# Two-layer cross-attention and expert kernel: spare rows of the first layer's scatter buffer zeroed by scatters, and its TensorE program reordered

### What does this kernel compute?

```python
def _L0_ffn_ref(X, routing_W, expert_bias, sW1, sb1, sW2, sb2, rW1, rb1, rW2, rb2):
    E = 8
    K = 2
    B, T, d = X.shape
    shared = jax.nn.silu(X @ sW1 + sb1) @ sW2 + sb2
    logits = jnp.einsum('btd,ed->bte', X, routing_W) + expert_bias
    activation = jnp.sqrt(jax.nn.softplus(logits))
    top_vals, top_idx = jax.lax.top_k(activation, K)
    combine = jnp.sum(jax.nn.one_hot(top_idx, E, dtype=X.dtype) * top_vals[..., None], axis=-2)
    Xf = X.reshape(-1, d)
    cf = combine.reshape(-1, E)
    hdn = jax.nn.silu(jnp.einsum('nd,edh->enh', Xf, rW1) + rb1[:, None, :])
    y = jnp.einsum('enh,ehd->end', hdn, rW2) + rb2[:, None, :]
    routed = jnp.einsum('ne,end->nd', cf, y).reshape(B, T, d)
    return shared + routed
...
    x = x + _L0_xattn_ref(ctx_1024, _layernorm(x, axis=-1), L0_xattn_conv_w, L0_xattn_conv_b, 512, 512, 4)
    x = x + _L0_ffn_ref(_layernorm(x, axis=-1), ...)
    x = x + _L1_xattn_ref(_layernorm(x, axis=-1), ctx_1024, ctx_1024, ...)
    x = x + _L1_ffn_ref(_layernorm(x, axis=-1), ...)
```

### What does the change do?

- The plain transfers that write zeros over the scatter buffer are gone. VectorE works out, behind `choose`, the numbers of the rows that no token takes (exactly 8 times 128 in each group), and GpSimd sends eight more indirect transfers of zeros to them after each group's rows. The slots are loaded when these have landed, too.
- Only one pair of heads, not two, is folded ahead of the scores of group 0. ScalarE's copies of the experts' biases move behind these scores.
- The shared expert of group 0 is split: quads 0 and 1 run before the scores of group 1, quad 2 behind them, and quad 3 after the ranks of group 1. For this the turned rows of group 1 get buffers of their own, in the memory of the key and value weights.
- GpSimd's setting of constants moves ahead of its first weight loads.

```diff
-            sp.dma_start(rows_of[0], zeros.to_broadcast([P, LS, XW])).then_inc(s["zeroed0"], 16)
...
-                sp.dma_start(rows_of[1][:, k * j:k * j + k, :], zeros.to_broadcast([P, k, XW])).then_inc(s["zeroed1"], 16)
...
+                sp.wait_ge(s["l_sz"], 16 * E * (g + 1))
...
             def send_rows(g):
 
-                po.wait_ge(s[f"zeroed{g}"], 16 * (1, PAIRS)[g])
                 po.wait_ge(s["rout"], g + 1)
...
+                po.wait_ge(s["l_zr"], g + 1)
+                for z in range(E):
+                    po.indirect_dma_start(
+                        XS, bass.IndirectOffsetOnAxis(ap=zslot[:, g, z:z + 1], axis=0),
+                        zero4[:, :], None).then_inc(s["l_sz"], 16)
...
             keys_values(0)
-            fold(0)
+            fold(0, False)
+            scores(0)
+            keys_values(1)
+            keys_values(2)
+            ranks(0)
             fold(1, False)
-            scores(0)
-            keys_values(2)
-            keys_values(3)
-            ranks(0)
-            fold(2, False)
-            for j in range(3, PAIRS):
+            for j in range(2, PAIRS):
                 fold(j)
-            shared(0)
+            shared(0, 1)
             scores(1)
+            shared(2)
             ranks(1)
+            shared(3)
             routed(0)
-            shared(1)
+            shared(4, 5, 6, 7)
             routed(1)
             meet()
...
                 ve.sem_inc(s["rout"], 1)
+
+                count, upto, free = (ta[:, E * k:E * k + E] for k in range(3))
+                past = wk12[:, 0:E * E].rearrange("p (z e) -> p z e", e=E)
+                nc.vector.tensor_copy(count, tc_[:, cols_:2 * cols_].rearrange("p (e t) -> p e t", e=E)[:, :, n - 1])
+                ve.drain()
+                nc.vector.tensor_tensor_scan(upto, ones8[:, :], count, 0.0, ALU.mult, ALU.add)
+                ve.drain()
+                tt(upto, upto, count, ALU.subtract)
+                ve.drain()
+                stt(free, te[:, :], float(P), upto, ALU.mult, ALU.subtract)
+                ve.drain()
+                tt(past, bc(freeno[:, :], E), rep(free, E), ALU.is_ge)
+                ve.drain()
+                tt(past, past, rep(count, E), ALU.mult)
+                ve.drain()
+                nc.vector.tensor_reduce(upto, past, AX.X, ALU.add)
+                ve.drain()
+                stt(zslot[:, g, :], upto, float(LS * P * g), freeno[:, :], ALU.add, ALU.add).then_inc(s["l_zr"], 1)
```

More of the change, by code:

```diff
@@ L137, in build @@
         slots, slots_y = (sb(n, [P, 2, TILES], I32) for n in ("slots", "slots_y"))
+        zslot = sb("zslot", [P, LG, E], I32)
+        freeno = sb("freeno", [P, E])
         slot, slot_y = ([v[:, k, :] for k in range(2)] for v in (slots, slots_y))
@@ L172, in build @@
         xT4 = sb("xT4", [P, LQ, DC, QN], stack=s1)
-        b2_raw = [[convw_sb[r:r + 1, :, :, :].rearrange("p k c n -> p (k c) n"), CT[r:r + 1, 0:1, :]] for r in (0, 32)]
+        xTq = [xT4[:, q, :, :] for q in range(LQ)] + [v[:, k, :].rearrange("p (c n) -> p c n", c=DC) for v in (wk_sb, wv_sb) for k in range(2)]
+        b2_raw = [[convw_sb[r:r + 1, :, :, :].rearrange("p k c n -> p (k c) n"), CT[r:r + 1, 0:1, :]] for r in (32, 64)]
         sw1_sb = sb("sw1_sb", [P, DC, H0], stack=s1)
@@ L243, in build @@
         VD = nc.dram_tensor("vw_dram", [NB, P, PAIRS, D], F32).ap()
-        names = """consts ctx_in u_in x_in0 x_in1 x_in2 x_in3 s_in0 s_in1 s_in2 s_in3 wq_in kvo_in w_in0 w_in1 w_in2 w_in3 w_hi w_lop w_lod cols_in rest_in cw_in l1_in zeroed0 zeroed1
+        names = """consts ctx_in u_in x_in0 x_in1 x_in2 x_in3 s_in0 s_in1 s_in2 s_in3 wq_in kvo_in w_in0 w_in1 w_in2 w_in3 w_hi w_lop w_lod cols_in rest_in cw_in l1_in
             u_norm q_cs
@@ L249, in build @@
             b2_in b2_hi b2_lo b2_zero sw_in rw_in
-            l_sa l_sb l_sc2 l_nr l_tp l_xa l_xd l_lg l_lt l_tn l_ev l_su l_hs l_sy l_xu
+            l_zr l_sa l_sb l_sc2 l_sz l_nr l_tp l_xa l_xd l_lg l_lt l_tn l_ev l_su l_hs l_sy l_xu
             f_tp f_xt f_h f_hs f_y f_ys
@@ L303, in _ @@
             x_rows(1)
-            zeros = zero4[:, :].rearrange("p (a d) -> p a d", a=1)
-            rows_of = [XS[LS * P * g:LS * P * (g + 1), :].rearrange("(p r) d -> p r d", p=P) for g in range(LG)]
-            k = LS // PAIRS
             sp.wait_ge(s["kvo_in"], 16 * 3)
@@ L474, in _ @@
             po.sem_inc(s["consts"], 1)
[L476 to L484, removed]
             for k in range(2):
@@ L497, in _ @@
                     allow_small_or_imprecise_dtypes=True)
+            po.iota(freeno[:, :], pattern=[[P, E]], base=0, channel_multiplier=1,
+                    allow_small_or_imprecise_dtypes=True)
             po.iota(slotno[:, :], pattern=[[1, SM]], base=0, channel_multiplier=0,
@@ L508, in _ @@
             po.sem_inc(s["consts"], 1)
+            po.memset(b2p[:, :, :].bitcast(F32), 0.0)
+            po.drain()
+            po.sem_inc(s["b2_zero"], 1)
+            po.wait_ge(s["s_in1"], 16 * 4)
+            po.dma_start(wq_sb, wq.rearrange("(c p) n -> p c n", p=P)).then_inc(s["wq_in"], 16)
+            po.wait_ge(s["x_in0"], 16)
+            for dst, src in ((wk_sb, wk), (wv_sb, wv)):
+                po.dma_start(dst, src.rearrange("(c p) n -> p c n", p=P)).then_inc(s["kvo_in"], 16)
+            po.dma_start(wo_sb, wo.rearrange("(j p) n -> p j n", p=P)).then_inc(s["kvo_in"], 16)
             def after(n):
@@ L767, in scores @@
                 if g == 0:
-                    pe.wait_ge(s["k_sb"], 2)
-                    pe.wait_ge(s["v_sb"], 2)
-                    pe.wait_ge(s["st_sb"], 8)
+                    pe.wait_ge(s["k_sb"], 1)
+                    pe.wait_ge(s["v_sb"], 1)
+                    pe.wait_ge(s["st_sb"], 4)
                 rows_t(q0)
@@ L779, in scores @@
                     elif q == LQ + 1:
-                        pe.wait_ge(s["l_ev"], 2 * LQ)
+                        pe.wait_ge(s["l_ev"], 4)
                     for c in range(DC):
-                        last = mm(bank[3 + 2 * (q % 2)][0:E, :], roT[0][:, c, :], xT4[:, q % LQ, c, :], c == 0, c == DC - 1)
+                        last = mm(bank[3 + 2 * (q % 2)][0:E, :], roT[0][:, c, :], xTq[q][:, c, :], c == 0, c == DC - 1)
                     last.then_inc(s["l_lg"], 1)
@@ L804, in shared_up @@
                 for c in range(DC):
-                    last = mm(bank[2 + q % 2], sw1_sb[:, c, :], xT4[:, q % LQ, c, :], c == 0, c == DC - 1)
+                    last = mm(bank[2 + q % 2], sw1_sb[:, c, :], xTq[q][:, c, :], c == 0, c == DC - 1)
                 last.then_inc(s["l_su"], 1)
@@ L819, in shared_down, with shared @@
                 last.then_inc(s["l_sy"], 1)
[L821 to L826, removed]
+            def shared(*quads):
+                shared_up(quads[0])
+                for q in quads:
+                    if q + 1 in quads:
                         shared_up(q + 1)
@@ L1197, in scores @@
                     ac.wait_ge(s["l_tp"], q + 1)
-                    if q >= LQ:
-                        ac.wait_ge(s["l_su"], q - LQ + 1)
-                    act(xT4[:, q % LQ, 0, :], bank[q % 2 ^ 1], ACT.Copy).then_inc(s["l_xa"], 1)
+                    act(xTq[q][:, 0, :], bank[q % 2 ^ 1], ACT.Copy).then_inc(s["l_xa"], 1)
                     if q > q0:
@@ L1210, in softplus, with shared @@
                 act(sp_e[:, :, :], sp_e[:, :, :], ACT.Ln, bias=1.0).then_inc(s["spd"], 1)
-            def shared(g):
+            def shared(*quads):
                 def silu(q):
@@ L1218, in silu @@
                     act(hsh[q % 2], bank[2 + q % 2], ACT.Silu, bias=b1c[:, E:E9]).then_inc(s["l_hs"], 1)
[L1220 to L1223, removed]
+                silu(quads[0])
+                for q in quads:
+                    if q + 1 in quads:
                         silu(q + 1)
                     ac.wait_ge(s["l_sy"], q + 1)
-                    if g:
+                    if q >= LQ:
                         ac.wait_ge(s["l_xu"], q - LQ + 1)
@@ L1229, in shared @@
                         ac.wait_ge(s["st_out00"], 16 * len(range(0, PAIRS, DEEP)))
-                    for h, k in enumerate((6, (5, 4)[g])):
+                    for h, k in enumerate((6, (5, 4)[q // LQ])):
                         act(ysh[q % LQ][:, 512 * h:512 * h + 512], bank[k], ACT.Copy).then_inc(s["l_ev"], 1)
@@ L1268, in _ @@
             keys_values(0)
-            fold(0)
-            fold(1, False)
+            fold(0, False)
+            scores(0)
+            keys_values(1)
+            keys_values(2)
             ac.wait_ge(s["b2_in"], 16 * 4)
             ac.wait_ge(s["b2_zero"], 1)
-            for raw, r_ in zip(b2_raw, (0, 32)):
+            for raw, r_ in zip(b2_raw, (32, 64)):
                 for v, (n0, n1) in zip(raw, ((0, E), (E, E9))):
@@ L1276, in _ @@
             last.then_inc(s["b2_hi"], 1)
-            scores(0)
-            keys_values(2)
-            keys_values(3)
             softplus(0)
-            fold(2, False)
```

(16 more changed lines are left out.)

### Where does the old version spend its time?

One profiled execution on the slowest core, in us unless ns is written; L12 is line 12 of the kernel. 1 busy time (PEld: TensorE's weight loads), 2 busy tenths in 40 slices (PEclk: granted clock), 3 DMA queues, 4 the chain that ended last, 5 costly groups with the idle time before them and its releaser, 6 DMA issues.

```text
span 1135.6 us, 17728 instructions
## 1 busy us (share of the span) xinstructions
PE 863.1 (76%) x4677; PEld 720.7 (63%) x4678; DVE 583.1 (51%) x1332; ACT 380.6 (34%) x806; POOL 454.7 (40%) x360
## 2 busy tenths in 40 slices
PE   3987735798978796979585763179999999999350
PEld 2645515686766686878444761169898989898240
DVE  5578252344556898989648836623333333333010
ACT  1466422364653333334122313123333333333010
POOL 2105426307735586836006684630000000388526
PEclk9799866799988898989797976589999999999775
DMA  7999814557973041410301127122222222377725
GB/s 242 309 279 319 273 62 153 165 173 172 227 183 78 11 116 28 102 15 1 111 1 62 65 86 237 52 85 65 65 63 67 64 64 68 86 133 130 169 58 97
DMA packets 121889, 134.38 MB, mean 118 GB/s; under 512 B 11319, under 2 KB 115692, under 8 KB 120812
## 3 DMA queue, kind: packets, MB, share of 16 engines
q1 hardware_dynamic: 95656, 95.69, 27.6%
q0 software_dynamic: 25664, 38.03, 15.8%
q10 hardware_dynamic: 518, 0.04, 0.0%
HBM read 72.48 MB, written 61.24 MB: 118 GB/s over the span
## 4 chain that ended last, share of the span: by engine, by line
PE 29%; POOL 14%; DVE 8%; issue 6%; DVEq 2%; DMA 1%; another core or an unknown queue 1%; ACT 1%; SPq 0%; POOLq 0%; ACTq 0%
PE psum L953 12%; POOL X L603 9%; PE psum L660 9%; PE psum L1042 2%; POOL xs_dram L581 2%; POOL pr L575 2%; PE psum L962 2%; PE psum L1023 2%; PE psum L941 1%; POOL X L543 1%; PE psum L902 1%; DVE sm L1871 1%; DVEq L1872 1%; DVE ta L1480 1%
## 5 line engine op out<-in xcount | busy, mean ns | idle before, releaser
L603 POOL DMA_INDIRECT X<-ys_dram,slots_y x64 | 99.0, 1547 | 276.0 <-DMA ys_dram<-B 257.1
L1803 DVE TENSOR_TENSOR B<-psum,B 128x384 f32<-128x384 f32 x80 | 44.6, 558 | 236.4 <-PE psum L953 202.7
L543 POOL DMA_INDIRECT X<-yl_dram,slots_y x64 | 101.6, 1587 | 64.4 <-DMA yl_dram<-fy 41.7
L953 PE MATMUL psum<-w13h,xTh 128*128 x320 | 117.6, 367 | 9.6 <-DVE xTl L1815 6.7
L660 PE MATMUL psum<-w_sb,B 128*128 x480 | 118.6, 384 | 1.6 <-ACT B L1354 1.6
L953 PE MATMUL psum<-w13l,xTh 128*128 x320 | 109.3, 341 | 0.0
L953 PE MATMUL psum<-w13h,xTl 128*128 x320 | 109.3, 341 | 0.0
L518 POOL DMA_INDIRECT xs_dram<-N,slots x64 | 64.2, 1002 | 111.1 <-DVEq L1690 74.4
L575 POOL TENSOR_TENSOR pr<-pr,sm 128x1024 f32<-128x1024 f32 x32 | 64.5, 2016 | 75.6 <-DVE sm L1873 75.5
L660 PEld LDWEIGHTS psum<-w_sb,B 128*128 128x128 f32 x480 | 85.7, 192 | 11.2 <-issue 2.7
L953 PEld LDWEIGHTS psum<-w13h,xTh 128*128 128x128 f32 x320 | 61.4, 192 | 31.3 <-issue 31.2
(11 more groups left out here) (254 smaller groups left out, 1934.5 us busy)
## 6 DMA issues: line engine op xcount, KB each, us to landing
fx<-xs_dram SPq DMA_DIRECT2D x80, 130.0 KB
B<-xs_dram SPq DMA_DIRECT2D x80, 130.0 KB
yl_dram<-fy SPq DMA_DIRECT2D x80, 128.0 KB
ys_dram<-B SPq DMA_DIRECT2D x80, 128.0 KB
w13l<-in_L_ffn_W_dram SPq DMA_DIRECT2D x8, 768.0 KB, 8.0
xs_dram<-zero SPq DMA_DIRECT2D x1, 5200.0 KB, 28.4
xs_dram<-zero SPq DMA_DIRECT2D x8, 650.0 KB
X<-in_x_dram SPq DMA_DIRECT2D x4, 1024.0 KB, 11.0
```

The lines of the kernel that those rows point to most:

```text
L543: po.indirect_dma_start(X[:, t, :], None, YL[b // 2], bass.IndirectOffsetOnAxis(ap=slot_y[k][:, t:t + 1], axis=0), compute_op=ALU.add).the ...
L603: po.indirect_dma_start(X[:, t, :], None, YS[g], bass.IndirectOffsetOnAxis(ap=slot_y[k][:, t:t + 1], axis=0), compute_op=ALU.add).then_inc ...
L953: last = nc.tensor.matmul(bank[2 + 2 * half + b][:, 0:H1], a[b][:, c, :], w, start=c == i == 0, stop=c == DC - 1 and i == 2)
L1803: tt(hs[b], bank[4 + b][:, 0:H1], hs[b], ALU.mult).then_inc(s["e_hg"], 1)
```

### What were the times without the change?

| what | us |
|---|---|
| median of 3 runs | 1124.41 |
| the profiled execution, its own time | 1137.4 |
| the profiled execution, span of its records | 1135.6 |
| TensorE busy | 863.1 (76%) |
| VectorE busy | 583.1 (51%) |
| GpSimd busy | 454.7 (40%) |
| ScalarE busy | 380.6 (34%) |

### Did it help?

New time over old: 1.0104, so slower.

The changed kernel takes 1138.15 us (median of 26 executions, 1130.34 to 1147.64), the kernel before beside it 1126.61 us (26 executions, 1118.59 to 1135.79). The ratio is 1.0104 with a 95% interval of 1.0077 to 1.0130: slower by about 1%. Medians of the kernel before differ from chip to chip by more than half a per cent (1126.61 here, 1117.79 beside four of the experiments), so between chips only ratios are compared. The ratios leave disturbed executions out and the medians do not, so the quotient of two medians can differ from the ratio given by some tenths of a per cent.

The account below looks back on a forecast made before the run. One chain bounds the first layer: folding's end, group 0's shared expert, group 1's scores, VectorE's choice, routed slots. Slots some 17 us earlier, less about 5 us for slower slots, net 12 to 15 us: 1111 us, between 1099 and 1123.

Parts of the forecast that it names:

- The first slot some 17 us earlier: First layer: group 0's routed slots, beginning at 168.7 us, should begin some 17 us earlier, with group 0's rows there.
- 9.7 of two quads: Shared expert of group 0: two of four quads moved behind group 1's scores, 9.7 us then running beside VectorE's choice.
- 2 of one pair: Folding ahead of the first scores: one pair of heads less, counted at 2 us.
- The stall of 8.1 us goes with the zeros: TensorE behind the folding: 8.1 us lost to staging copies waiting for stores beside 10.4 MB of zeros; the change removes it.
- Ten us more of scatters beside the slots cost about 5 us: Slots run at half speed while group 1 is scattered, 100 against 201 matmuls in 30 us; 10 us more cost about 5.
- What follows shifts along unchanged.: Everything after the first layer's gain: moves earlier with it unchanged, keeping the net gain of 12 to 15 us.
- The named way to a slower end: Group 0's scatters with zeros hold the first slot in place; each group's longer half-speed stretch costs 5 us unpaid, about 1130.
- The scatters' own time: GpSimd: group 0's scatters start about 5 us earlier; eight more at 0.96 + 0.30 us each add 10 us.

### Why was the prediction wrong?

The prediction was a gain of 12 to 15 us (1111 us, at most 1123), and the kernel became slower by 1.04% [0.77, 1.30], to 1138.15 us against 1126.61 us.

**The main cause is the sixteen added scatters of zeros.** With them alone, in the old order and with the 10.4 MB of plain zeros gone, the kernel took 1.0137 times the time of before [1.0093, 1.0181]. With the new order alone, and the plain zeros kept, it took 0.9979 times [0.9950, 1.0008]. The product, 1.0116, is the measured change within its interval. With each of the sixteen sent twice it took 1.0306 times [1.0234, 1.0379], so that sixteen more cost another 2.0% (1.0306 / 1.0104). The traces show where: the routed slots of group 0 run slowly as long as GpSimd scatters group 1 beside them, and 40 slots take 79 to 81 us without added scatters, 89 to 93 with eight more a group, and 100 with sixteen more. The clearest pair is the new order with plain zeros against the new order with the added scatters, those of group 0 held back until TensorE had made the ranks (the counts that give group 1's tokens their rows). On one chip the median rose by 12.4 us, from 1116.67 to 1129.03 us, and in the traces these 40 slots took 11.7 us longer (81.0 to 92.7 us).

The sum of the prediction had two terms, and both failed: 17 us gained by an earlier first slot, where the new order alone brought 0.2% (about 2 us), and 5 us given back to the added scatters, where these alone cost 1.37% (about 15 us).

Point by point:

- *The first slot some 17 us earlier.* It came 3.6 us earlier (168.7 to 165.1 us in the traces). Up to the scores of group 1 the size was nearly right: it gave 20 us (8.1 of the stall, 9.7 of two quads, 2 of one pair), and they came 16.4 us earlier, the stall having fallen from 8.13 to 3.90 us only. The new row numbers cost VectorE 2.0 us, where 3 were counted (from the choice's end to the first slot 3.4 instead of 1.4 us). What was left out is that the eight scatters of group 0, moved to 140 to 150 us, then stand beside the ranks of group 1: the ranks' matmul is recorded at 142.1 us, and VectorE gets its result at 153.05, after 10.80 us. With the zeros sent behind the ranks instead, that wait was 1.44 us, and the first slot came at 153.9 us. Not every result beside the zeros is held so: in the old order with the added scatters, the ranks' copy waited 0.20 us while zeros were sent.
- *The stall of 8.1 us goes with the zeros*, since the copies into the staging buffers wait for stores that share the transfers' time with them. That wait was misread. By the trace's semaphore records the last copies' two buffers had been stored out by 98.7 and 101.1 us, and the copies began at 115.39 us, right behind TensorE's signals (115.37 and 115.44) of matmuls recorded as ended at 107.54 and 108.40 us, while group 0's rows were scattered. So this too was a late result of TensorE. In the new order the stall was 3.90 us without the plain zeros and 4.48 us with them. In the old order it was 0.69 us without them and 5.6 to 8.4 us in three traces with them, so that a part of the zeros in it is not ruled out.
- *Ten us more of scatters beside the slots cost about 5 us.* This term was mis-sized: group 0's slots became 9.1 us longer (80.2 to 89.3 us). The size came from a stretch, 190 to 220 us, in which the slots looked half as fast as later, but which left out the slots' first 20 us, with 46 matmuls only. From 170 us to the last scatter the kernel before has 132 matmuls in 45.0 us, 2.9 a microsecond against 6.7 in 220 to 250 us, so 44% of the later speed; that alone would have made the 5 us 5.6. The greater error is that the speed does not stay there: with the added scatters the same 132 take 53.6 us, so that the 8.6 us more beside scatters brought no matmul more, and with twice as many the rate is 1.3 a microsecond (70 in 54 us).
- *A gain at the first slot is a gain at the end.* ("What follows shifts along unchanged.") Beside scatters the slots did not stay unchanged. Sending the zeros behind the ranks brought the first slot 11.1 us forward, but the 40 slots then took 92.7 instead of 89.3 us, the second layer started 4.3 us earlier in the traces, and the time went from 1.0104 to 1.0082 only. With the new order alone the shift does reach the second layer in the traces, in full against the first trace of the kernel before (first slot 168.7 to 153.4 us, second layer 337.6 to 322.8), for 9.8 of 15.1 us against the one from the same chip. That the time changed by 0.2% only (0.9950 to 1.0008) belongs to the next point.
- *The trace stood for the time.* It did not, for the kernel before. Its traced execution took 1137.4 us, 11 us over the median of the executions beside the changed kernel; in two more traces the same difference was 11 and 14 us. Traced executions of the changed kernel and of the order alone lay within 1.5 us of their medians. The added scatters in the old order show what this hides: 1132.9 us traced against 1131.95 us for the kernel before traced on the same chip, and yet 1.37% in time. A gain of 12 to 15 us was thus read from an execution that was itself 11 us too long, and what the new order removes in the trace seems to be, for the greater part, what an untraced execution of the kernel before does not have. That is argued from the totals alone: where in the program an untraced execution is shorter, no record shows, and it stays open. Some of it may stand behind the first layer, where the three traces of the kernel before take 797.6 to 798.5 us and those of the five other kernels 792.8 to 796.3.
- *The named way to a slower end* was that group 0's scatters and zeros hold the first slot where it was, and that the longer slow stretch then costs 5 us unpaid, 1130 us in all. It had the right culprit and the right sign. The link was another: the slots did not wait for the zeros to land, but VectorE waited for a result of TensorE while the zeros were sent. And the unpaid cost was 9 us.
- *The scatters' own time* was right: 10 us a group (140.39 to 150.20, 209.74 to 219.63 us), and the rows of group 0 started 6.2 us earlier, where 5 were expected.

That the added scatters cost the time, and cost it in the slots beside them, is shown by adding them, putting plain zeros in their place and moving them; that they held the ranks' result is shown for the changed kernel's order alone. What in the chip makes a scatter do this is not settled. A kernel with no zeroing of either kind was not tried, so the price of the plain zeros by themselves is not known.

### What carries over to other kernels?

Price an indirect transfer by what the other engines lose while it is sent, not by its own 1.27 us: here sixteen of them, off the chain by their own time, cost 1.4% when they replaced 10.4 MB of plain transfers, though they carry only 2 MB. Before a gain is read from a trace, hold the traced execution's own time against the median, and trust no gain that is smaller than the gap between them. When two parts of a change work against each other, time each alone: here the two ratios multiplied to that of the whole (1.0116 against 1.0104), and showed which part cost the time.

### What did the runs show of the hardware that was not expected?

**Results of TensorE arrive late while scatters are sent.** The trace records each update of a semaphore beside the end of the instruction that makes it. Before 340 us, updates by ScalarE and VectorE come within 0.4 us of the recorded end. Of TensorE's some come much later, 34 in the kernel before and 38 in the kernel after by more than 0.5 us, and only while GpSimd sends scatters or within some 3 us behind them; none does while it sends the 32 indirect gathers of group 0's results (257 to 324 us before, 262 to 328 after). Around the zeros of group 0 in the kernel after, and at the stall behind the folding in the kernel before (read from the trace's semaphore records; us):

```
result of TensorE          recorded end   update seen   later by
after: shared expert, quad 2     141.62        150.20        8.6
after: ranks of group 1          142.30        153.02       10.7
after: shared expert, quad 3     144.07        153.08        9.0
before: folding, last results    107.54        115.37        7.8
                                 108.40        115.44        7.0
```

The first of them comes at the very end of the last scatter of zeros (150.20 us). Full DMA engines are not the reason there: at 140 to 150 us transfers take 30% of their time. The records cannot tell whether the signal was late or the matmul itself. The Trainium skill, "Perfetto Trace Analysis", section "Tensor Engine Instruction (MATMUL, LD_WEIGHTS)", says that TensorE's end time is an estimate from the instruction's size and not observed. The trace agrees in so far as these ends and their updates lie up to 10.7 us apart; no run here shows which of the two is the true end.

**Small operations of VectorE can slow down beside scatters.** With each scatter of zeros sent twice, most dependent operations of 0.17 to 0.23 us started 1.4 us apart, where they had stood 0.24 us apart with the zeros sent once. The scatters beside them follow each other every 1.27 us; whether the two are linked, no run shows.

**A kernel's traced execution can be 1% longer than its untraced ones, and a close variant's not:** 10.8 to 13.7 us in three of three traces of the kernel before, at most 2.6 us either way in four of its variants. On one chip its traced execution (1131.95 us) lies above all 47 untraced ones (1111.33 to 1128.01).
